# Retention layer: output sums taken two tiles behind the transposes, with elementwise work moved between engines

## The diff under test

Per step, the scores move from one tile back to two, and stand ahead of the gate and the projections; the outputs close the step. The q, k and v projection is cut into two functions, with the transposes of q and k of the tile one back between them; the gate comes before v and waits for the transposed x instead of v. The state's sums go into the bank of the outputs, all products with the state come first, then the state's sums, then the products with the scores. Rotated q and k, and v, have three buffers. The loop has two steps more. The norm of x and the spreading of q over the two heads of a pair go from VectorE to ScalarE, the rest of x and the gated products to GpSimd (but for the last batch's gated products). The projections of a batch stand in steps 6, 7 of the next batch and 0, 1 of the one after, one in each.

```diff
+        BUFFERS = 3
...
         ps_qkt = ps("ps_qkt", [P, BANK])
-        ps_state = ps_qkt[:, 0:KT * PAIR]
         ps_yp = ps("ps_yp", [P, BANK])
-        ps_y = ps_yp[:, 0:C]
+        ps_y, ps_state = ps_yp[:, 0:C], ps_yp[:, C:C + KT * PAIR]
...
                     pool.wait_ge(ln_moments, (b + 1) * MOMENT_STEPS)
                     pool.tensor_tensor(rstd[:, own], vare[:, own], expo[:, own], ALU.pow).then_inc(ln_rstd, 1)
+                    pool.wait_ge(ln_rstd, b + 1)
+                    pool.tensor_tensor(offset[:, own], mean[:, own], rstd[:, own], ALU.mult).then_inc(ln_offset, 1)
+                    pool.wait_ge(ln_offset, 2 * b + 1)
+                    pool.tensor_scalar(offset[:, own], offset[:, own], -1.0, None, ALU.mult).then_inc(ln_offset, 1)
+
+                def x_low(i):
+
+                    pool.wait_ge(xnt_high_ready, i - WHOLE + 1)
+                    pool.wait_ge(xnt_ready, i + 1)
+                    pool.tensor_tensor(one_pass(xnt_low[:, i % 2, :, :]), xnt[:, i % 2, :, :], xnt_high[:, i % 2, :, :],
+                                       ALU.subtract).then_inc(xnt_low_ready, 1)
+
+                def gated(b, n):
+                    pool.wait_ge(gate_ready, (b + 1) * TPB)
+                    pool.wait_ge(ynorm_ready, b * 4 + 2 * n + 2)
+                    for k in range(KT):
+                        half = slice(n * HALF, (n + 1) * HALF)
+                        pool.tensor_tensor(ynorm[:, k, half], ynorm[:, k, half], silu_g[:, b % 2, k, half], ALU.mult) \
+                            .then_inc(gated_ready, 1)
 
                 def sum_rotation(i):
                     pool.wait_ge(rope_parts, (i + 1) * 3)
-                    if i >= 2:
-
-                        pool.wait_ge(y_in_psum, i - 1)
-                    pool.tensor_tensor(roped[:, i % 2, :], rope_t1[:], rope_t2[:], ALU.add).then_inc(rope_done, 1)
+                    if i >= BUFFERS:
+
+                        pool.wait_ge(y_in_psum, i - BUFFERS + 1)
+                    pool.tensor_tensor(roped[:, i % BUFFERS, :], rope_t1[:], rope_t2[:], ALU.add).then_inc(rope_done, 1)
 
                 def sum_state(i):
                     pool.wait_ge(state_masked, states_before(i + 1))
@@ -316,20 +338,25 @@
 
                 ln_root_first()
                 ln_root(0)
-                for i in range(TILES):
+                for i in range(TILES + 2):
                     b, t = step_of(i)
+                    if state_of(i - 3):
+                        sum_state(i - 3)
+                    if i >= TILES:
+                        continue
+                    if i >= WHOLE:
+                        x_low(i)
+                    if t == 4 and b > 0:
+                        gn_inverse_root(b - 1)
+                    if t in (5, 6) and b > 0:
+                        gated(b - 1, t - 5)
+                    sum_rotation(i)
                     if t == TPB - 2 and b < B - 1:
                         ln_root(b + 1)
-                    if state_of(i - 2):
-                        sum_state(i - 2)
-                    sum_rotation(i)
                     if i == 0:
                         split_weights_low()
-                    if t == 3 and b > 0:
-                        gn_inverse_root(b - 1)
                     if 6 <= i < 6 + 2 * PIECES and i % 2 == 0:
                         split_low(i // 2 - 3)
-                sum_state(TILES - 2)
                 gn_inverse_root(B - 1)
...
+                def norm(i):
+                    b, t = step_of(i)
+                    if i == 1 or t == 0:
+                        act.wait_ge(ln_offset, 2 * b + 2)
+                    if i >= 2:
+                        act.wait_ge(xt_in_psum, i - 1)
+                    act.activation(xn[:, i % 2, :], x[:, i, :], ACT.Identity, bias=offset[:, t:t + 1], scale=rstd[:, t:t + 1]) \
+                        .then_inc(xn_ready, 1)
+
+                def spread_q(i):
+                    if i >= 2:
+                        act.wait_ge(score_in_psum, i - 1)
+                    act.wait_ge(qkt_ready, i + 1)
+                    for h in range(2):
+                        act.activation(q_par[:, i % 2, :, h, :], qkt[:, i % 2, 0:KT, :], ACT.Copy, scale=par_of[:, h:h + 1]) \
+                            .then_inc(q_par_ready, 1)
...
+                    if i + 1 < TILES:
+                        norm(i + 1)
+                    if 5 <= i < 5 + 2 * PIECES and i % 2 == 1:
+                        split_high((i - 5) // 2)
+                    gate_out(i)
+                    if b > 0 and t in (5, 6):
+                        normed(b - 1, t - 5)
+                    if i >= 1:
+                        qk_out(i - 1)
+                        spread_q(i - 1)
+                    v_out(i)
                     if i >= 2:
                         y_out(i - 2)
-                    v_out(i)
-                    if b > 0 and t == 4:
-                        normed(b - 1, 0)
-                    gate_out(i)
-                    qk_out(i)
-                    if b > 0 and t == 4:
-                        normed(b - 1, 1)
-                    if 5 <= i < 5 + 2 * PIECES and i % 2 == 1:
-                        split_high((i - 5) // 2)
+                qk_out(TILES - 1)
+                spread_q(TILES - 1)
                 y_out(TILES - 2)
                 y_out(TILES - 1)
...
                 def transpose_x(i):
                     pe.wait_ge(xn_ready, i + 1)
                     if i >= 1:
-                        pe.wait_ge(gate_ready, i)
+                        pe.wait_ge(v_ready, i * 3)
...
+                def project_v(i):
+
+                    pe.wait_ge(gate_ready, i + 1)
...
                 def gate(i):
-                    pe.wait_ge(v_ready, (i + 1) * 3)
+
+                    pe.wait_ge(xnt_ready, i + 1)
...
                 def transpose_qk(i):
                     pe.wait_ge(rope_done, i + 1)
                     if i >= 1:
-                        pe.wait_ge(q_par_ready, i)
-
-                        pe.wait_ge(state_masked, states_before(max(0, i - 1)))
+
+                        pe.wait_ge(qkt_ready, i)
...
+                def sums_read(i):
+
+                    if i >= 1:
+                        pe.wait_ge(yt_ready, i)
+                        if states_before(i):
+                            pe.wait_ge(state_masked, states_before(i))
+
                 def outputs(i):
                     b, t = step_of(i)
                     pe.wait_ge(v_ready, (i + 1) * 3)
+                    sums_read(i)
+                    n_pairs = pairs_through(i + 2)
+                    if n_pairs:
+                        pe.wait_ge(x_added, n_pairs)
+                    n_steps = gn_read_through(i + 2)
+                    if n_steps:
+                        pe.wait_ge(gn_step, n_steps)
+                    if t >= 2:
+                        pe.wait_ge(state_ready, sums_before(i))
+                    for k in range(KT if t >= 1 else 0):
+                        for g in range(GROUPS):
+                            rows = slice(g * PAIR, (g + 1) * PAIR)
+                            pe.matmul(ps_y[rows, k * P:(k + 1) * P], state[rows, k, :], qkt[rows, i % 2, k, :],
+                                      start=(k == 0), stop=False, skip_group_check=True)
                     if t < TPB - 1:
-
-                        pe.wait_ge(qkt_ready, min(i + 2, TILES))
                         for k in range(KT):
                             for g in range(GROUPS):
                                 rows = slice(g * PAIR, (g + 1) * PAIR)
                                 own = slice(k * P + g * PAIR, k * P + (g + 1) * PAIR)
                                 mm = pe.matmul(ps_state[rows, k * PAIR:(k + 1) * PAIR],
-                                               roped[:, i % 2, C + own.start:C + own.stop], v[:, i % 2, own],
-                                               start=True, stop=True)
+                                               roped[:, i % BUFFERS, C + own.start:C + own.stop], v[:, i % BUFFERS, own],
+                                               start=(t == 0 and k == 0), stop=True, skip_group_check=True)
                         mm.then_inc(state_in_psum, 1)
-                    if i >= 1:
-                        pe.wait_ge(yt_ready, i)
-
-                        n_pairs = pairs_before(i + 2)
-                        if n_pairs:
-                            pe.wait_ge(x_added, n_pairs)
-                        n_steps = gn_read_before(i + 2)
-                        if n_steps:
-                            pe.wait_ge(gn_step, n_steps)
-                    if t >= 1:
-                        pe.wait_ge(state_masked, states_before(i))
-                    if t >= 2:
-                        pe.wait_ge(state_ready, sums_before(i))
+                    pe.wait_ge(probs_ready, i + 1)
                     for k in range(KT):
-                        for g in range(GROUPS if t >= 1 else 0):
-                            rows = slice(g * PAIR, (g + 1) * PAIR)
```

(167 more changed lines are left out.)

36 lines of the change are left out of this document (9 added, 27 removed).

## The computation

```python
x = x + retention(_layernorm(x), ...)
x = x + _L0_ffn_ref(_layernorm(x), ...)
x = x + _L0_attn_b_ref(_layernorm(x), ...)      # recurrence
x = x + _L0_ffn_ref(_layernorm(x), ...)

def retention(x, w_qkv, w_gated, w_proj, gn_weight, gn_bias):   # 16 heads of 16
    q, k, v = split(x @ w_qkv.T)
    q, k = _rope_xpos(q, k, T)
    scores = einsum('bhtd,bhsd->bhts', q, k) * HEAD_DIM ** (-0.5) * decay_mask
    y = einsum('bhts,bhsd->bhtd', scores, v)
    # group norm: mean and variance of each head over its 16 channels and all 1024 tokens of a batch
    yn = (yt - mean) / sqrt(var + GN_EPS) * gn_weight + gn_bias
    return (silu(x @ w_gated.T) * yn) @ w_proj.T
```

## The kernel as it stood

| | busy us of the whole span | 110 to 160 us | 160 to 210 us | 210 to 260 us |
|---|---|---|---|---|
| TensorE matmul (PE) | 1148.6 (85%) | 48.21 | 47.49 | 47.99 |
| TensorE weight load (PEld) | 818.7 (61%) | 36.09 | 35.60 | 35.31 |
| VectorE (DVE) | 927.6 (69%) | 40.82 | 42.26 | 40.06 |
| ScalarE (ACT) | 612.8 (45%) | 18.01 | 19.81 | 21.21 |
| GpSimd (POOL) | 551.3 (41%) | 14.32 | 18.54 | 16.74 |
| granted clock | 0.934 | 1.00 | 1.00 | 1.00 |

### Profiler output for the unedited kernel

How to read it: one execution, slowest core, us unless ns; L and a number is a source line. 1 busy time by engine, 2 the same in 40 slices (tenths; PEclk the granted TensorE clock), 3 DMA queues, 4 the chain that set the end, 5 groups by cost and what they waited for, 6 DMA issues and landing times. The chain is left out here.

```text
span 1350.1 us, 34954 instructions
## 1 busy us (share of the span) xinstructions
PE 1148.6 (85%) x14041; PEld 818.7 (61%) x14041; DVE 927.6 (69%) x1959; ACT 612.8 (45%) x1310; POOL 551.3 (41%) x537
## 2 busy tenths in 40 slices
PE   7999999975699999478999999899987648999970
PEld 4677777763588888235555555555555436888850
DVE  6778787757765655568778797877854376656546
ACT  3344343413355555153736456374653233555534
POOL 3333233202377776325162341516321105777750
PEclk9999999988799999698999999999997679999995
DMA  8132222009643332200000101000000195333338
GB/s 305 55 109 95 88 93 86 35 1 346 209 170 104 104 102 89 72 32 3 33 3 33 33 3 33 4 32 4 2 2 3 33 387 159 104 103 103 105 108 336
DMA packets 50682, 125.66 MB, mean 93 GB/s; under 512 B 7648, under 2 KB 26976, under 8 KB 47712
## 3 DMA queue, kind: packets, MB, share of 16 engines
q1 hardware_dynamic: 36896, 86.20, 17.8%
q0 software_dynamic: 13632, 37.24, 8.8%
HBM read 79.63 MB, written 43.78 MB: 91 GB/s over the span
## 5 line engine op out<-in xcount | busy, mean ns | idle before, releaser
L1090 POOL DMA_INDIRECT ffn_xs<-xn_rows,ffn_from_row x142 | 137.7, 969 | 123.0 <-DVE ffn_second_y_at L1472 80.4
L1098 POOL DMA_INDIRECT y_rows<-ffn_ys,ffn_to_row x142 | 140.2, 987 | 54.9 <-issue 35.2
L1253 PE MATMUL ffn_ps_h<-ffn_w_high,ffn_xst 128*128 x568 | 155.1, 395 | 0.7 <-issue 0.7
L1500 DVE TENSOR_TENSOR ffn_act_in<-ffn_silu_g,ffn_ps_h 128x256 f32<-128x256 f32 x142 | 59.9, 422 | 139.1 <-ACT ffn_silu_g L1132 139.1
L1132 ACT ACTIVATE ffn_silu_g<-ffn_ps_h 128x256 f32<-128x256 f32 x142 | 54.8, 386 | 144.3 <-PE ffn_ps_h L1253 144.3
L1273 PE MATMUL ffn_ps_o<-ffn_w,ffn_act_t 128*128 x284 | 117.2, 435 | 0.5 <-DVE ffn_act_t L1505 0.5
L1253 PEld LDWEIGHTS ffn_ps_h<-ffn_w_high,ffn_xst 128*128 128x128 f32 x568 | 97.3, 190 | 18.2 <-issue 1.2
L1833 POOL TENSOR_TENSOR rec_mixed_w<-rec_mixed_w,rec_xnt 128x512 f32<-128x512 f32 x16 | 17.2, 1090 | 200.0 <-DVE rec_mixed_w L2635 200.0
L1253 PE MATMUL ffn_ps_h<-ffn_w_low,ffn_xst 128*128 x284 | 89.8, 398 | 0.0
L644 DVE TENSOR_TENSOR ret_probs<-ret_score,ret_causal 128x2048 f32<-128x2048 f32 x32 | 73.3, 2292 | 18.2 <-PE ret_score L485 18.2
L1275 PE MATMUL ffn_ps_o<-ffn_w,ffn_act_t 128*128 x284 | 79.2, 279 | 0.0
(11 more groups left out here) (353 smaller groups left out, 2890.2 us busy)
## 6 DMA issues: line engine op xcount, KB each, us to landing
home<-y_rows SPq DMA_DIRECT2D x30, 512.0 KB, 4.8
w_split<-home SPq DMA_DIRECT2D x24, 512.0 KB, 4.3
ffn_w_high<-w_split SPq DMA_DIRECT2D x8, 1024.0 KB, 8.8
ffn_w_low<-w_split SPq DMA_DIRECT2D x8, 1024.0 KB, 10.6
ffn_w<-w_split SPq DMA_DIRECT2D x8, 1024.0 KB, 14.6
home<-in_f_w SPq DMA_DIRECT2D x12, 512.0 KB, 5.8
xn_rows<-home SPq DMA_DIRECT2D x12, 512.0 KB, 11.7
out<-x SPq DMA_DIRECT2D x8, 512.0 KB, 5.7
```

Of the source, the lines that this page charges most:

```text
L1090: pool.indirect_dma_start(xs[:, n % SLOTS, :], None, xn_rows[:], bass.IndirectOffsetOnAxis(ap=from_row[:, n:n + 1], axis=0)) \
L1098: pool.indirect_dma_start(y_rows[:], bass.IndirectOffsetOnAxis(ap=to_row[:, m:m + 1], axis=0), ys[:, m % SLOTS, :], None).then_inc(ys_stor ...
L1253: mm = pe.matmul(ps_h[:, u % 2, :], one_pass(xst[:, u % 2, part, k, :]), one_pass(w1[w_part][k][:, bass.ds(e, E_COLUMNS)]), start=(part + ...
L1500: dve.tensor_tensor(act_in[:, u % 2, :], silu_g[:, u % 2, :], ps_h[:, u % 2, FF:2 * FF], ALU.mult) \
```

## Measured

New time over old: 0.9919, so faster.

The changed kernel takes 1340.58 us in the median of 13 runs (1331.97 to 1345.88). The kernel before took 1349.5 us in 13 runs beside them (1342.36 to 1357.38). The medians differ by 8.9 us. The ratio of the runs on the same chip is 0.9919 with a 95% interval of 0.9897 to 0.9940: faster by 0.8%, or about 11 us. The forecast of 1327 us meant a gain of 21 us, about twice as much.

What follows compares the result with a forecast made beforehand. The retention layer was taken as bound by TensorE's program order; 26 us saved less 7 us back gave 19, put at 21 with small waits, so 1327 us, 8 in 10 between 1311 and 1342.

Steps and rivals of the forecast that it cites:

- the gate's wait: Gate in the retention layer: its 8.8 us wait for v's copies becomes one for the transposed x behind scores; 6 us saved.
- the start: First steps of the retention layer: the prediction had no term for a loss there.
- the size of GpSimd's delay: GpSimd's longer chain: gated products delay the next rest of x by 1 to 2 us in three batches; 4 us back.
- Weight loads idle at hand-overs, so the gain comes from there.: TensorE's four groups of loads, 49.4 us idle: 10 us saved at the state's sums, 10 at products with state and scores.
- ScalarE has room for the norm and the spreading of q.: ScalarE, 18.01 of 50 us busy, takes up about 1.2 us more in each of 32 tiles and has room.
- The last two steps cost 3 us.: End of the layer's loop: the last two steps have less beside them to hide the mask; 3 us back.
- VectorE doesn't become the limit.: VectorE, 40.82 of 50 us busy, loses 785 and 464 ns a tile and the rest of x, so it doesn't limit.
- other small waits: Small waits of TensorE beyond the named terms go too, raising the expected gain from 19 to 21 us.

## Afterwards

### Where the prediction was right, and which of its steps failed

The change made the kernel 0.8% faster (ratio 0.9919, 0.9897 to 0.9940; about 11 us of 1349.5, or 8.9 between the medians), where 1327 us and a gain of 21 us were forecast. The time lies in the range given, 1311 to 1342 us, near its upper end.

The main cause of the gain is that TensorE's new order and banks take away its own hand-over waits in the 32 steps of the retention layer. With these, all elementwise work left on VectorE and VectorE's norm early in the step, the stretch from the transposes of tile 2 to the last group-norm statistics fell from 265.7 to 245.2 us, and the kernel to a ratio of 0.9874 (0.9818 to 0.9930). With the whole change it is 244.9 us. The moved elementwise work alone, in the old order, made it 274.5 us and the kernel 1% slower (1.0104, 1.0067 to 1.0140). So the moves as a whole brought nothing in the steady part. In the new order they cancel: with only the rest of x put back on VectorE the stretch is 236.8 us, so the other moves gave 8.4 us and the rest of x took 8.1 back.

Three steps failed inside the layer: the gate's wait, the start, which was put at nothing, and the size of GpSimd's delay. One failed behind it: a gain in the layer was taken to arrive whole at the end.

- **"Weight loads idle at hand-overs, so the gain comes from there."** Right. The loads for the state's sums lost 10.5 us of idle time (16.0 to 5.5), where 10 were said; the loads of the products with state and scores 14.0 (21.6 to 7.6), where 10 were said. Counted with their busy time these are 11.2 and 10.0 us. How much of it the bank gave and how much the order wasn't tried apart. The price of a change of tile shape was taken as 0.2 us, all on the path. That was too high: with two more such changes put back into 28 tiles the idle time grew by 10.8 us, 0.2 for each, but the stretch by 5.4 us against 243.5, about 0.1 us for each. The Trainium skill, page "TensorEngine Tiling (Array Packing)", section "Key Properties", says that a change of the tiling mode drains TensorE. The idle times of 0.2 us at these places agree with it.
- **"The gate no longer waits, 6 us saved."** Wrong. Its weight loads had 11.8 us of idle before and 12.7 after. The wait for v's copies became one for the copy of the transposed x, 10.8 us: the scores in between were taken to hide it, and don't quite.
- **"ScalarE has room for the norm and the spreading of q."** This step failed at the start. It was argued from the steady part, where there is room (though at 600 and twice 501 ns a tile, not the 1.2 us that VectorE took); the first steps were not looked at. There ScalarE's norm of tile 1 waits for GpSimd, which has a power and two small products to do, and TensorE stands still for 2.27 us before its first v. Then the granted clock is 0.50 (1.2 GHz) between 15 and 20 us, where the kernel before had 1.00. Tile 2 starts at 26.9 instead of 21.7 us. With the waits nearly as they are, but idle time filled with 16 transposes that nobody reads, the clock stayed at 1.00 and tile 2 started at 22.7: about 4 of the 5.2 us are the clock. To put the gate's silu ahead of that norm brought back only 0.9 us, as the clock fell all the same. ScalarE's norm isn't the whole cause: in the old order, with the same norm on ScalarE, the clock stayed at 1.00 and tile 2 started at 22.7. In the new order with the norm left on VectorE it started at 20.6 when the norm came early in the step, but at 24.3, at a low clock again, when it came last. What tips the clock in the new order isn't shown.
- **"GpSimd's longer queue costs 4 us."** Right in kind, too small, and not where it was said. With the rest of x back on VectorE and all else as changed, the stretch fell from 244.9 to 236.8 us and the ratio to 0.9845 (0.9794 to 0.9895): 8.1 us. The prediction looked at the gated products. But the seven waits of TensorE's weight loads for the rest of x all stand behind a split of weights on GpSimd; behind a power and a split TensorE stood still for 2.55 us, the longest of them.
- **"The last two steps cost 3 us."** Not seen: TensorE's waits behind the last transposes of q and k, up to the last statistics, are 1.03 and 1.46 us, where they were 0.78 and 2.13.
- **"VectorE doesn't become the limit."** Right for the change. Even with all the work left to it, at 223.56 of 240 us busy, it let TensorE through in 245.2 us, though TensorE then waited 6.0 us for its rest of x. What matters first is where its work stands. With the norm last in the step, beside GpSimd's sum of the rotation, VectorE was as busy (222.16 us) and the stretch was 258.6.
- **What was left out: the rest of the kernel.** The first product of the expert layer came 17.2 us earlier, and the span ended only 11.1 us earlier. The recurrence, with the same program, took 5.9 us longer in this profile, at a lower granted clock in places (the products of its keys took 6.73 us in place of 3.67). From its first operation to the last router product it took between 537.8 and 550.8 us in the nine kernels profiled, 541.9 in the kernel before. All but two of the others had more than 547, so a gain in the first layer was worth 5 us less at the end in most of them. It isn't only the profiled executions: the changed kernel's 13 runs show a gain of about 11 us, and not 17. Nor does it need an earlier start: with the moved work alone the router started 9.4 us later than in the kernel before, and the kernel took 12 to 14 us more (by the mean of its runs and by the ratio). The cause stays open.

So the layer gained 17.2 us, near the 19 that the sum of its terms gave, and partly by luck. The gate (about 7 us short), the start (5.2) and GpSimd (4 more than said) took some 16 us that the sum didn't have. Against them, the last two steps didn't cost their 3 us, and other small waits gave more than the 2 us that were added for them: the loads for the first part of q and k, for one, lost 5.4 us of idle time (5.9 to 0.5). Not all of it is placed. About 6 of the 17 us were then lost behind the layer.

### What to carry to other kernels

Idle time of weight loads at hand-overs shows what a new order of a busy TensorE can bring, but add the busy time of the loads on both sides, and count a change of tile shape at about half of its gap (0.1 of 0.2 us here). Before work is moved to another engine, look at the first steps as well as the steady part: here waits that added about 1 us brought some 4 us of low clock with them. Test the parts of a change alone, and the moves one by one: here the order brought the gain, and of the moves that came with it, those to the good (8.4 us) and the one to the bad (8.1 us) cancelled in the steady part.

### What the runs showed of the hardware

- VectorE's norm (fp32, 128 x 256, one SBUF operand and two scalars for each partition) took 404 ns in the kernel before and 1365 ns when it ran together with GpSimd's sum of two SBUF tiles. The Trainium skill, page "SBUF — State Buffer", section "Who interferes with whom", says that VectorE and GpSimd share a pair of ports, that VectorE operations of this kind (`tensor_scalar`) can take both pairs, and that whichever issues second then waits for the whole instruction of the other. The trace agrees: the norm's 1365 ns are its own 404 and 961 more, three quarters of the sum's 1271 alone, and it ends just behind the sum. The sum itself went from 1271 to 1648 ns, but it took 1729 with the norm elsewhere, so the norm isn't needed for that part.
- TensorE's granted clock fell to 0.50 while TensorE stood idle for 2.27 us, after 0.56 us of idle and 1.16 us of products. In the kernel with the silu first it fell between 13 and 14 us, with 1.29 us of idle ahead of the same products and 0.78 behind them. With transposes of the identity in those gaps it stayed at 1.00.
- A norm with scale and bias for each partition takes 600 ns on ScalarE for 128 x 256, a copy with a scale 501; the rest of x, 128 x 256, takes 730 ns on GpSimd and 420 on VectorE.
